# Filling passes of TensorE moved to unused columns of the other forget bank, and bias copies spread over steps

### What is the reference?

```python
def lstm(x, h0, Wx, Wh, b):
    xp = x @ Wx + b                      # all time steps
    for t in range(64):                  # h, c: 16 x 128
        a = xp[:, t] + h @ Wh            # 4 gates of 128
        i, f, o, g = sigmoid(a_i), sigmoid(a_f), sigmoid(a_o), tanh(a_g)
        c = f * c + i * g
        h = o * tanh(c)
h1 = lstm(x, cond, ...)                  # cond: 16 x 128
x = x + ((h1 @ Wt.T) @ (h1 @ Wp.T).T / sqrt(128)) @ (h1 @ Wg.T)
h2 = lstm(x, zeros, ...)
x = x + relu(h2 @ W1 + b1) @ W2 + b2     # W1: 128 x 512
```

### What does the change do?

A pass without use now writes into columns 128 to 511 of fbank[1 - p], the forget bank of the chunk whose steps are not running. It adds (`start=False`) a product of ones over 384 columns, where the old passes had 512, and no wait stands ahead of it. The numbers of such passes for each step t are in FILL1 and FILL2, for layer 1 and layer 2; they stand after the step's other work without a wait and before the projections into the shared banks. The tile of 512 ones is gone: the operand repeats a tile of 128.

Each bias copy now counts on the semaphore by itself. In layer 1 two copies are made at t = 0 and one at t = 1, in layer 2 one each at t = 0, 1 and 2. A step waits ahead of the first pass of each gate only for that gate's copy.

```diff
@@ -47,8 +47,8 @@
     NJ = f_w1.shape[1] // P
 
 
-    WARM1 = [0, 0, 0, 0, 1, 3, 1, 3]
-    WARM2 = [0, 2, 1, 1, 2, 2, 1, 1]
+    FILL1 = [0, 4, 1, 2, 1, 4, 2, 4]
+    FILL2 = [2, 2, 1, 2, 2, 2, 3, 3]
     GI, GF, GO, GG = range(4)
     SEEDED = [GG, GI, GO]
...
+
+            def keep_warm(n):
+
+                for k in range(n):
+                    nc.tensor.matmul(fbank[k % 2][:, :], warm_w[:], warm_four, start=True, stop=True)
+
+            def fill(p, n):
 
                 for _ in range(n):
-                    nc.tensor.matmul(bank[:, :], warm_w[:], warm_x[:], start=True, stop=True)
+                    nc.tensor.matmul(fbank[1 - p][:, P:4 * P], warm_w[:], warm_three, start=False, stop=True,
+                                     skip_group_check=True)
 
             def initial(layer, g):
 
                 return nc.tensor.matmul(step_out(0, 0, g), wh[layer][:, gate_cols(g)], h0[:], start=False,
                                         stop=True, skip_group_check=True)
 
-            def add_zeros(n, layer, count):
-
-                pe.wait_ge(o_done[layer], count)
-                for _ in range(n):
-                    nc.tensor.matmul(bankV[:, :], zeros[:, 0:P], warm_x[:], start=False, stop=True,
-                                     skip_group_check=True)
-
             def top_product(layer, out, made=2):
 
                 pe.wait_ge(scale_made[layer], made)
                 nc.tensor.matmul(out, ones[:], w_diag[:], start=True, stop=True).then_inc(top_ready[layer], 1)
 
-            def step(layer, s, count, o_parts=None, after_seeds=None):
+            def step(layer, s, count, o_parts=None, after_seeds={}):
 
                 p, t = s // CH, s % CH
 
                 def passes(h, g, parts):
+                    if h is h_hi and 0 in parts and g in after_seeds:
+                        pe.wait_ge(seeded, after_seeds[g])
                     for part in parts:
                         last = nc.tensor.matmul(step_out(p, t, g), wh_parts[layer][:, part, gate_cols(g)],
                                                 h[:, (s - 1) % STEPS, :],
@@ -409,8 +412,6 @@
                 pe.wait_ge(h_ready[layer], count)
                 nc.tensor.matmul(step_out(p, t, GF), whf[layer][:], ring[:, (s - 1) % STEPS, :],
                                  start=False, stop=True, skip_group_check=True).then_inc(f_ready[layer], 1)
-                if after_seeds is not None:
-                    pe.wait_ge(seeded, after_seeds)
                 pe.wait_ge(hi_ready[layer], count)
                 passes(h_hi, GG, (0, 1))
...
+            keep_warm(7)
+            fill(0, 1)
             pe.wait_ge(ident_ready, 2)
...
+                fill(p, FILL1[t])
+                if last:
+                    fill(p, {2: 1, 3: 3, 4: 1}.get(t, 0))
                 if t in (3, 4):
                     for g in (SEEDED[0:2], SEEDED[2:3])[t - 3]:
-                        pe.wait_ge(seeded, i * 2 + (p + 1))
+                        pe.wait_ge(seeded, i * 6 + (3 * p + 3))
                         pe.wait_ge(o_done[0], i * STEPS + (s + 1))
                         if last:
                             initial(1, g)
@@ -527,14 +532,17 @@
                     pe.wait_ge(scores_kept, i * 2 + (p + 1))
                     pe.wait_ge(o_done[0], i * STEPS + (s + 1))
                     early_attention(rows[:, p, D:2 * D], 0, 0, 2 * P)
-                elif t not in (0, 3, 4) and not (first and s == 1):
-                    add_zeros(1 + (t == 1), 0, i * STEPS + (s + 1))
+
+            def seeds_before(c, t):
+
+                return {1: {GG: c * 3 + 1, GI: c * 3 + 2}, 2: {GO: c * 3 + 3}}.get(t, {})
 
             for s in range(STEPS):
                 if s == 1:
                     pe.wait_ge(parts_ready[0], 4)
                 if s > 0:
-                    step(0, s, s, o_parts=PARTS[0] if s == 1 else None, after_seeds={2: 1, CH + 1: 2}.get(s))
+                    step(0, s, s, o_parts=PARTS[0] if s == 1 else None,
+                         after_seeds=seeds_before(1, s - CH) if s > CH else {GG: 3} if s == 2 else {})
                 if s == 8:
                     pe.wait_ge(seeds2_kept, 1)
...
+                    step(0, s, i * STEPS + s, after_seeds=seeds_before(i * 2 + s // CH, s % CH))
                     beside1(i, s)
             for s in range(STEPS):
                 if s == CH:
...
                     pe.wait_ge(x2_first, 2)
                 if s > 0:
-                    step(1, s, s, after_seeds={4: NCH + 1, 12: NCH + 2}.get(s))
+                    step(1, s, s, after_seeds={4: {GG: 3 * NCH + 1}, 5: {GI: 3 * NCH + 2}, 6: {GO: 3 * NCH + 3},
+                                               12: {GG: 3 * NCH + 4, GI: 3 * NCH + 5}, 13: {GO: 3 * NCH + 6}}.get(s, {}))
...
+                fill(s // CH, {2: 1, 3: 2, 12: 2, 13: 1, 14: 1, 15: 1}.get(s, 0))
                 if s in (4, 5, 6):
-                    pe.wait_ge(seeded, NCH + 1)
+                    pe.wait_ge(seeded, 3 * NCH + s - 3)
                     pe.wait_ge(o_done[1], s + 1)
                     last = project_gate(1, 1, SEEDED[s - 4], x2T[:, 1, :])
...
                 if s == 12:
                     pe.wait_ge(x2_done, NB // 2)
                     project_gate(1, 0, GF, x2T[:, 2, :])
-                    pe.wait_ge(seeded, NCH + 2)
+                    pe.wait_ge(seeded, 3 * NCH + 4)
...
                     ffn_down(3).then_inc(y_ready, 2)
-                if s in (2, 13, 14, 15):
-                    add_zeros(1, 1, s + 1)
             with pe.Fori(1, ITER) as i:
                 for s in range(STEPS):
                     p, t = s // CH, s % CH
-                    step(1, s, i * STEPS + s, after_seeds=i * 2 + (p + NCH + 1) if t == 1 else None)
                     c = i * 2 + p
+                    step(1, s, i * STEPS + s,
+                         after_seeds={SEEDED[t - 1]: c * 3 + (3 * NCH + t)} if t in (1, 2, 3) else {})
                     if t == 0:
                         pe.wait_ge(y_copied, c + 1)
-                        keep_warm(bankY, 2)
                         for j in range(2):
                             ffn_up(1 - p, j)
...
+                    fill(p, FILL2[t])
                     if t in (3, 6, 7):
-                        pe.wait_ge(seeded, c + (NCH + 1))
+                        pe.wait_ge(seeded, c * 3 + (3 * NCH + {3: 1, 6: 2, 7: 3}[t]))
                         pe.wait_ge(o_done[1], i * STEPS + (s + 1))
                         last = project_gate(1, 1 - p, {3: GG, 6: GI, 7: GO}[t], xin[:, 1 - p, :])
                         if t == 7:
                             last.then_inc(x2_projected, 1)
-                    if WARM2[t]:
-                        add_zeros(WARM2[t], 1, i * STEPS + (s + 1))
 
             pe.wait_ge(xres_loaded[1], 16 * (ITER + 1))
...
@@ -807,27 +817,25 @@
             def keep_seeds(k):
 
                 act.wait_ge(bias_spread, k + 1)
-                return nc.scalar.copy(seeds[0][:, k, :], shared_cols(1, SEEDED[k]))
-
-            def seed(layer, p):
-
-                for k, g in enumerate(SEEDED):
-                    last = nc.scalar.copy(shared_cols(1 - p, g), seeds[layer][:, k, :])
-                last.then_inc(seeded, 1)
+                nc.scalar.copy(seeds[0][:, k, :], shared_cols(1, SEEDED[k])).then_inc(seeded, 1)
+
+            def seed(layer, p, kinds):
+
+                for k in kinds:
+                    nc.scalar.copy(shared_cols(1 - p, SEEDED[k]), seeds[layer][:, k, :]).then_inc(seeded, 1)
 
             def beside1(i, s, first=False, last=False):
 
                 p, t = s // CH, s % CH
                 if first and s == 1:
                     for k in range(3):
-                        last_kept = keep_seeds(k)
-                    last_kept.then_inc(seeded, 1)
+                        keep_seeds(k)
                 if first and s == 7:
                     act.wait_ge(bias_spread, 6)
                     nc.scalar.copy(seeds[1][:].rearrange("p k n -> p (k n)"), bankU[:, 0:3 * P]
                                    ).then_inc(seeds2_kept, 1)
-                if t == 0 and not (first and s == 0):
-                    seed(int(last), p)
+                if t < 2 and not (first and s < 2):
+                    seed(int(last), p, ((0, 1), (2,))[t])
                 if t == 1:
                     c = at(act, i * 2 + (p + 1))
                     act.wait_ge(x_transposed, i * 2 + (p + 2))
@@ -866,8 +874,7 @@
                 if s == 0:
                     act.wait_ge(rows0_ready, 1)
                     nc.scalar.copy(rows0[:], bankU[:, 0:D]).then_inc(rows0_kept, 1)
-                if s in (3, 11):
-                    seed(1, s // CH)
+                seed(1, s // CH, {3: (0,), 4: (1,), 5: (2,), 11: (0, 1), 12: (2,)}.get(s, ()))
                 if 2 <= s < 2 + NB // 2:
                     q = s - 2
                     act.wait_ge(outer_ready, q + 1)
@@ -876,8 +883,8 @@
             with act.Fori(1, ITER) as i:
                 for s in range(STEPS):
```

(37 more changed lines are left out.)

### Where does the old version spend its time?

One profiled execution on the slowest core, in us unless ns is written; L12 is line 12 of the kernel. 1 busy time (PEld: TensorE's weight loads), 2 busy tenths in 40 slices (PEclk: granted clock), 3 DMA queues, 4 the chain that ended last, 5 costly groups with the idle time before them and its releaser, 6 DMA issues.

```text
span 428.1 us, 14450 instructions
## 1 busy us (share of the span) xinstructions
PE 389.4 (91%) x4744; PEld 295.1 (69%) x4828; DVE 271.1 (63%) x1697; ACT 209.9 (49%) x1450; POOL 7.8 (2%) x20
## 2 busy tenths in 40 slices
PE   8899999999999999998989989999999999899996
PEld 6776666666666666666679766777777767667765
DVE  5666666656666665666558766656666666666664
ACT  2657554555555555555455544434434444444442
POOL 7000000000000000000000000000000000000000
PEclk9999999999999999999899999969889999999999
DMA  5000111110011111000000000000000000000000
GB/s 182 10 18 4 21 20 18 18 18 13 6 18 18 18 18 18 9 10 14 15 15 2 26 20 3 18 18 18 18 0 18 18 18 18 13 6 18 18 18 13
DMA packets 11695, 8.19 MB, mean 19 GB/s; under 512 B 1097, under 2 KB 11129, under 8 KB 11674
## 3 DMA queue, kind: packets, MB, share of 16 engines
q1 hardware_dynamic: 10874, 6.17, 7.2%
q0 software_dynamic: 512, 1.22, 0.8%
q10 hardware_dynamic: 288, 0.52, 0.4%
HBM read 2.87 MB, written 1.05 MB: 9 GB/s over the span
## 4 chain that ended last, share of the span: by engine, by line
PE 75%; ACT 10%; DVE 8%; issue 5%; DVEq 0%; ACTq 0%
PE fbank L410 18%; PE bankV L390 9%; PE bankU L379 5%; PE gbank L404 4%; PE bankU L603 4%; PE bankY L610 4%; ACT fgate L784 4%; PE ibank L404 3%; PE bankV L404 3%; PE gbank L373 3%; PE bankV L373 3%; PE bankV L475 3%; DVE cell L973 3%; PE bankY L470 2%; DVE ring L981 2%
## 5 line engine op out<-in xcount | busy, mean ns | idle before, releaser
L410 PEld LDWEIGHTS fbank<-ring,whf 128*128 128x128 f32 x508 | 77.9, 191 | 71.1 <-DVE ring L981 66.5
L784 ACT ACTIVATE fgate<-fbank 128x16 f32<-128x16 f32 x254 | 46.8, 184 | 143.8 <-PE fbank L410 140.1
L410 PE MATMUL fbank<-ring,whf 128*128 128x16 f32 x508 | 99.1, 271 | 5.3 <-DVE ring L981 0.9
L970 DVE TENSOR_TENSOR scan<-fgate,cell 128x16 f32<-128x16 f32 x254 | 43.5, 171 | 82.4 <-ACT fgate L784 80.2
L981 DVE TENSOR_TENSOR ring<-cell,ogate_h 128x16 f32<-128x16 f32 x256 | 44.5, 174 | 41.7 <-ACT cell L799 41.6
L799 ACT ACTIVATE cell<-cell 128x16 f32<-128x16 f32 x256 | 43.0, 168 | 55.0 <-DVE cell L973 55.0
L973 DVE TENSOR_TENSOR_SCAN cell<-scan 128x32 f32<-128x32 f32 x256 | 59.4, 232 | 13.8 <-ACT scan L793 5.4
L390 PE MATMUL bankV<-warm_x,zeros 128*128 128x512 bf16 x169 | 59.3, 385 | 7.0 <-ACT ogate L796 6.0
L404 PE MATMUL ibank<-h_hi,wh_parts 128*128 128x16 f16 x508 | 62.1, 169 | 0.0
L404 PEld LDWEIGHTS gbank<-h_hi,wh_parts 128*128 128x128 f16 x508 | 50.6, 135 | 2.2 <-ACT seeds L810 0.3
L986 DVE TENSOR_TENSOR h_lo<-ring,h_hi 128x16 f16<-128x16 f32 x256 | 44.7, 175 | 8.8
(11 more groups left out here) (194 smaller groups left out, 647.1 us busy)
## 6 DMA issues: line engine op xcount, KB each, us to landing
rows_t<-rows SPq DMA_DIRECT2D x16, 128.0 KB
x_rows<-in_x_dram SPq DMA_DIRECT2D x17, 64.0 KB
out_dram<-y_sb SPq DMA_DIRECT2D x16, 64.0 KB
xres<-x2T SPq DMA_DIRECT2D x15, 64.0 KB, 1.9
xin<-x2T SPq DMA_DIRECT2D x14, 64.0 KB, 1.8
w<-in_L_ffn_W_dram POOLq DMA_DIRECT2D x2, 256.0 KB, 3.7
wh<-in_L_cond_Wh_dram ACTq DMA_DIRECT2D x1, 256.0 KB, 2.9
wx<-in_L_cond_Wx_dram ACTq DMA_DIRECT2D x1, 256.0 KB, 3.5
```

The lines of the kernel that those rows point to most:

```text
L410: nc.tensor.matmul(step_out(p, t, GF), whf[layer][:], ring[:, (s - 1) % STEPS, :], start=False, stop=True, skip_group_check=True).then_inc ...
L784: nc.scalar.activation(fgate[:], fbank[p][:, NB * t:NB * t + NB], ACT.Sigmoid, scale=1.0 / Z_UNIT).then_inc(f_done[layer], 1)
L970: nc.vector.tensor_tensor(out=fc_slots, in0=fgate[:], in1=c_psum, op=ALU.mult).then_inc(scan_inputs[layer], 1)
```

### How long did it take before?

| what | value |
|---|---|
| timed runs | 437.44, 437.51 and 428.19 us (median 437.44) |
| the profiled execution, its own time | 430.1 us |
| its span | 428.1 us |
| mean granted TensorE clock over the span | 0.979 |
| TensorE busy (matmuls) | 389.4 us, 91% |
| VectorE, ScalarE busy | 271.1 us (63%), 209.9 us (49%) |
| chain that ended last | PE 75%, ACT 10%, DVE 8%, issue 5% |
| passes of `add_zeros` and the like in bankV (L390) | 169 recorded, 379 ns median |
| passes of `keep_warm` (L379) | 133 recorded, 377 ns median at full clock |
| stretches of 5 us with a granted clock under 1, of those looked at | 205 to 215 us: 0.85, 0.81; 280 to 290 us: 0.52, 0.80; 305 to 315 us: 0.75, 0.57 |

### What was expected?

It took each of 256 time steps as a closed recurrence chain of 1.55 us, with TensorE's other work in the gap; 428.2 us less 3.7 (copies) less some of 6 (clock) gave 419 to 424.5, forecast 423 us, between 418 and 433.

### Faster or slower?

Change in run time: -2.4%.

The kernel after takes 418.64 us (median of 10 runs, 418.13 to 420.52). Ten runs of the kernel before, the first three among them, have a median of 431.65 us (426.96 to 438.94). The ratio, which leaves out the runs of the kernel before that took over 1.5% more than its fastest one, is 0.9755, with a 95% interval of 0.972 to 0.979: faster by about 2.4% (the two medians alone are 3.0% apart). The profiled execution took 418.54 us, its span is 416.5 us, 11.6 us less than the span of 428.1 us before.

What follows compares the result with a forecast made beforehand.

Steps and rivals of the forecast that it cites:

- its sum: Whole kernel: 428.2 us less 3.7 for the copies less some of 6 for the clock gives 419 to 424.5 us.
- The copies: Step behind the three bias copies: a wait for each gate takes off about 0.12 us at some 30 places, 3.7 us.
- The clock: TensorE's granted clock falls in three spells of the profile, one costing 2.3 us, together about 6 us; some of it comes off.
- The reason given for the clock: Two light steps before the spell: TensorE stands still until the output gate is read; new passes need no such wait.
- The other half: Same light steps: they get three passes of 384 columns each ahead of the output gate's read, for one of 512 behind.
- The rival: Passes end early, TensorE is still before each step, clock falls as often, only copies pay: 433.7 us; within 2%, chance 0.30.
- more or fewer passes cost nothing as long as they end in time: TensorE's gap in each 1.55 us step: filling passes are free if they end before the next ring product arrives.
- The spread of the runs before: Kernel before: the 9 us between runs at 428.19 and 437.44 us were put down to clock spells no profile shows.
- its other side: Case where only the copies pay: 437.4 us less 3.7 gives 433.7 us, within 2%, chance 0.30.

### Why was the prediction right, and which reason in it was not?

It forecast 423 us, 418 to 433 us, faster. Measured were 418.64 us beside 431.65 us, 2.4% faster by the ratio, so the direction and the range hold. But the time lies 4.4 us under the forecast, just under the 419 to 424.5 us of its sum, and 0.6 us above the end of the range. Two things in the sum were off and nearly balanced: it took the spells seen in an execution of 430.1 us off another run, of 428.2 us, which put it 1.9 us too low, and it left out the start of the kernel, which gave 1.8 us. That much of the fit is luck.

**Main cause: how the passes without use are spread over the steps of layer 2.** The kernel before put one pass each into the steps t = 6 and 7 (called thin steps below). With its passes' division among the steps given to the kernel after (in t = 6 and 7 one pass of 384 columns each), all else as it is, the time is 434.28 us, and the granted clock 0.96 in the profile. With four of the same 16 passes moved from t = 0, 1, 4 and 5 to t = 6 and 7, it is 418.66 us and the clock 1.00. These two kernels differ in one vector; their spans in the profiles are 12.0 us apart, where the whole change brought 11.6. In all ten spells (stretches at half clock) of the loop of layer 2 that the profiles of the kernel before, of that with the waits per gate alone and of that with the old division hold, the clock falls from 2.4 to 1.2 GHz 0.3 to 1 us after the end of t = 7, and the two or three steps behind take up to 2.57 us each in place of 1.55. What was not run is the kernel before itself with its own passes (512 columns, in bankV) moved to t = 6 and 7; that one pass of the new kind in each of them is not enough, the 434.28 us show.

The one spell of layer 1 in the profile before came behind t = 3 and 4 of the last chunk, where the projections are replaced by much smaller products; the kernel after has five extra passes in t = 2 to 4 there. That spell cost 0.9 us.

**The copies, forecast at 3.7 us: right in kind and size.** The step behind them takes 1.55 us in place of 1.67 at 31 chunk changes, 3.8 us in the traces. A wait per gate put into the kernel before, with the copies left where they were, does this alone: 428.72 us beside 433.14 us, with an interval of the ratio of 0.988 to 0.999, which is 0.3 to 5.1 us. That the copies are also spread over steps gave no further gain that the traces show.

**The clock, forecast at "some of 6 us" in the profiled execution: all that was there came.** Its three spells held 5.3 us, and the kernel after has none. The median moved by more than the profile, 13.0 against 11.6 us, since the median run of the kernel before was slower than its profiled one.

**The reason given for the clock was half wrong.** The prediction said that TensorE standing still until the output gate is read makes the steps light, and that passes without a wait mend this. Passes without a wait in the old division did not: 434.28 us, 5.6 us more than the kernel before with the waits per gate alone, which keeps its old passes and their waits (and has 512 columns where this one has 384 in t = 6 and 7, so that the 5.6 us have two possible causes). And with a wait for the output gate's read put ahead of the passes of the kernel after, with TensorE still for 0.28 us ahead of each group, the clock stayed at 1.00 and the time was 423.26 us. So the clock needs the passes in those steps; the missing wait is worth 4.6 us of room, without which two steps of a chunk in layer 1 become 1.64 and 1.63 us long in place of 1.55. The other half was right and stood in the same sentence: three passes of 384 columns in place of one of 512 in these steps. The rival, that passes ending early leave a gap in which the clock falls, did not come. That more or fewer passes cost nothing as long as they end in time held: 418.66 us with 16 of them in a chunk of layer 2, 418.64 with 17.

That TensorE's activity is what holds its clock shows most plainly with all passes of the steps taken out: 497.52 us and a clock of 0.552. The Trainium skill ("TensorE: Matmul & The Clock Gate", section "What's actually happening") has it that the default state is throttled and that activity releases the throttle; this run agrees with it. The section "A second HAM failure mode: psum-queue depth-cycling" of the same page of the Trainium skill tells of a kernel whose short standstills between groups of products made the clock swing. Here the longest wait of TensorE in the two steps ahead of the spell at 280 us was 0.27 us, and the spells went away by more passes in two steps, with a wait of 0.28 us still there.

**The start was missing from the sum.** In the profiles it gives 1.8 us. TensorE's first product starts at 1.07 us in place of 1.61, since VectorE no longer fills the tile of 512 ones first, and the first ring product comes at 9.85 us in place of 10.45. The two steps behind take 3.95 us in place of 4.92. This was not isolated, and the start varies by more than the 0.6 us: in the six profiles of kernels with the new start the first ring product comes at 9.49 to 10.96 us (the last with the three copies in one step and one wait for them again, where TensorE waited 0.45 us for the first input rows), in the two with the old start at 10.45 and 11.03 us.

**The spread of the runs before, 9 us, put down to spells: in part, as far as the mean clocks tell.** Of 19 runs of the kernel before the two quickest (426.85 and 427.02 us) have a mean clock of 0.992, while one of 437.46 us has 0.957. But a run of 436.19 us has 0.979, the same as the profiled one of 430.1 us, so something else adds up to 6 us in some of them. The median of the first three runs, from which the forecast worked out its other side, was high as well: 437.44 us, where ten gave 431.65.

**Still open:** why the same two thin steps are followed by a spell in only some chunks (two chunks of layer 2 in the profile before, five with the old division of the passes); whether the missing wait or the smaller pass made that kernel worse than the one with the waits per gate alone; why two of ten timed runs after take 420.5 us at clock 1.00; and what made the input transfer late in the profiled run with the three copies in one step and one wait for them.

### What carries over to other kernels?

When passes without use hold TensorE's clock, look at the granted clock by stretches and at the two or three steps ahead of each fall, and move passes there before adding any: moving four of sixteen was worth 12 us in the traces and about 13 us by the ratios here. Give such passes a target that no other engine reads at that time, so that they can start without a wait; with three passes in each of the thin steps the wait cost no clock, but 4.6 us of room. And where one semaphore value guards several copies, wait for each copy at its first use: 0.12 us at each of 31 places.

### What did the runs show of the hardware?

The clock fell though TensorE never stood still for more than 0.3 us in the two steps ahead (0.27 us twice before the spell at 280 us, 0.19 us before the one from 261.9 us with the old division of the passes). Nor does the busy share tell the stretches apart. These are three windows of 5 us up to the end of t = 7 of layer 2 (stretch, us, busy PE, PEld, DVE, ACT, POOL, clock, DMA share, GB/s). The first is of the kernel before with the waits per gate alone, whose clock fell at 281.9 us; the second of the kernel with the old division, whose clock fell at 261.9 us; the third of the kernel after with the waits put back, whose clock stayed at 1.00 throughout:

```profile
276.60:281.60 5.00, 4.45 (x59) 3.27 (x59) 3.27 (x22) 1.94 (x15) 0.00 (x0) 1.00 0.00 0
...
256.80:261.80 5.00, 4.58 (x60) 3.26 (x58) 3.24 (x22) 1.94 (x15) 0.00 (x0) 1.00 0.01 3
...
272.80:277.80 5.00, 4.44 (x60) 3.39 (x59) 3.28 (x22) 1.94 (x15) 0.00 (x0) 1.00 0.00 0
```

The least busy of the three kept its clock: 4.44 us, beside 4.45 and 4.58. It has three passes in each of t = 6 and 7 where the others have one. Timeline of TensorE (PE, and one weight load, PEld) in the kernel before ahead of the spell at 280 us, t = 6 and 7:

```profile
277.92 0.49 PE L373 MATMUL ibank<-xin,wx 128*128 128x128 f32 x2 [0.27 <-ACT ogate L796]
...
278.13 0.10 PEld L390 LDWEIGHTS bankV<-warm_x,zeros 128*128 128x128 bf16 x1
...
279.46 0.49 PE L373 MATMUL bankV<-xin,wx 128*128 128x128 f32 x2 [0.27 <-ACT ogate L796]
279.79 0.38 PE L390 MATMUL bankV<-warm_x,zeros 128*128 128x512 bf16 x1
```

The pass of t = 6 has only its weight load in the record, at 278.13 us; its matmul is one of those that are missing. The steps t = 6 and 7 in the kernel after, four chunks later:

```profile
321.55 0.65 PE L386 MATMUL fbank<-warm_w 128*128 128x384 bf16 x3
322.03 0.42 PE L372 MATMUL ibank<-xin,wx 128*128 128x128 f32 x2
...
323.10 0.65 PE L386 MATMUL fbank<-warm_w 128*128 128x384 bf16 x3
323.58 0.42 PE L372 MATMUL bankV<-xin,wx 128*128 128x128 f32 x2
```

At 1.2 GHz a feed-forward group takes 1.20 us in place of 0.69, and a step 1.77 us even where no pass is left on TensorE (14.4 us for a chunk of layer 2, with one step of 2.03), since the forget product and the passes behind it stand in the chain of the recurrence (77% of the chain that ended last is TensorE's in that profile). With the old division of the passes, the steps of a spell that hold a feed-forward group and passes without use take up to 2.57 us: the passes that hold the clock up make a spell dearer once it has come.
